# One transformer block on one core: x chunks loaded ahead, ones filled by VectorE, the last values products moved among the first maximum entries

## The chip, the cores and the metric

The kernel runs on one core of a Trainium2 chip. The metric is the device time of one execution in microseconds; a profile of one execution stands beside it. All times in rows are microseconds from the start of the profiled span unless marked ns. PE is TensorE, DVE is VectorE, ACT is ScalarE, POOL is GpSimd, SP is the engine that issues most of the DMAs.

## The reference

The input x is [1, 4096, 256], in float32. One block of a transformer, with layer norms without gain (16 heads of 16, causal):

```python
def attn(x):                       # x [1, 4096, 256]
    q, k, v = (heads(x @ W + b) for W, b in ((Wq, bq), (Wk, bk), (Wv, bv)))
    scores = where(causal, (q @ k.T) / sqrt(16), -1e5)      # per head, 4096 x 4096
    return merge(softmax(scores) @ v) @ Wo + bo
def ffn(x):
    return relu(x @ W1 + b1) @ W2 + b2                       # 256 -> 1024 -> 256
x = x + layernorm(attn(layernorm(x)))
x = x + layernorm(ffn(layernorm(x)))
```

## The kernel before

The sequence is cut into C = 8 chunks of 512 positions (four tiles of 128). There are three stages: projections (to about 108 us), attention (to about 1660 us), output projection and FFN (the rest). Every engine has its own program; semaphores order them. Products that need float32 accuracy are made from high and low halves (`_hi`, `_lo`) in three passes.

**Stage 1.** For each chunk VectorE normalises x (`layer_norm1`: statistics, then ScalarE's `deviation`, then `normalise` into `xn`, lines 985 to 1008), TensorE transposes `xn` into PSUM banks 0 and 1 (`transpose_x`, L713), ScalarE copies it twice (`copy_xT`, L572 and L573), GpSimd takes the low half (`low_xT`, L471). TensorE then makes q and k in four banks (`project_qk`, L723), ScalarE and VectorE take the banks away as high and low parts (`evacuate_qk` L581, `split` L1015), SP stores these four `parts` to a scratch in HBM (`store_parts`, L362) and, one chunk later, loads the stacked rows of the first pair of heads back into `qs[0]` and `ks[0]` (`load_first`, `load_stack`, L379 to L382). TensorE makes v in banks 6 and 7 (`project_v`, L746), and VectorE adds the bias into `vh` (`add_v_bias`, L1021). TensorE's order in a chunk is q and k, transposes of the next chunk, v. On TensorE, ScalarE, VectorE and GpSimd the chunks run in loops of two chunks a turn, with the last two written out.

There are two buffers of x (`x1`), so SP loads chunk c + 2 when chunk c has been normalised, in one queue with its other transfers:

```python
for c in range(C):
    if c + 2 < C:
        sp.wait_ge(xn_ready, c + 1)
        load_x(c + 2, c % 2)
    store_parts(c)
    if c:
        load_first(c - 1)
load_first(C - 1)
```

Rows of ones belong to each of the two key stacks (`ks[0]`, `ks[1]`, 2 x 32 partitions x 4096 each). GpSimd fills all four at the start (L462), and after that the ones of `vh` (L463). SP waits for all of GpSimd's constants before it copies `ident_rows` and `future_rows`.

**Stage 2.** The order is written out in steps. A unit is a pair of heads and a chunk of queries. For each unit TensorE first makes score products (`score_max`, L803, with `hide_future`, L794, on the diagonal) in a ring of two bank pairs (banks 0 to 3), and VectorE takes a row maximum of each entry (`row_max`, L1060). When a unit's last entry is done, the negated maximum is split by GpSimd, transposed by TensorE (`turn_shift`, L827), copied by ScalarE (`copy_shift`, L635) and sent by SP into the query stack as two shift rows (`send_shift`, L393); the steps of that unit can begin then. A step makes the scores again with the shift (`score_exp`, L783), ScalarE takes the exponential (L621), GpSimd masks the diagonal, and TensorE multiplies with `vh` (`values`, L856). Steps are numbered from -PROLOGUE: before step 0 there is one entry a step and nothing else, so PROLOGUE = 20 entries lead; afterwards `entries_at` spreads the entries so that each unit is finished SHIFT_STEPS = 8 before its own steps. There are 1152 steps and 1152 entries.

**Beside that.** The weights of stage 3 lie in `attn_sb`; ScalarE rounds nine pieces of them (`high_weights`, L614) in the first prologue steps, and GpSimd takes their low halves in steps 0 to 8 (L483). These halves share SBUF with `xT_hi`, `xT_lo` and the first stage's weights, so they are written after the last v product.

Of the kernel before, what the change touches and what calls it, by code (L numbers as in the profile page):

```python
# [21 lines left out]
def sandwich_block_kernel(nc, x, Wq, bq, Wk, bk, Wv, bv, Wo, bo, W1, b1, W2, b2, out):  # L22
# [3 lines left out]
    P = 128  # L26
    _, S, D = x.shape
    F = W1.shape[1]
    H = 16
# [42 lines left out]
    PROLOGUE = 20  # L72
    TAIL = 2 * BEHIND + 8
    entries_at, entered = {}, 0.0
# [74 lines left out]
    with ctx:  # L149
# [62 lines left out]


# [28 lines left out]
        x_in = [sem(f"x_in{b}") for b in range(2)]  # L242
# [97 lines left out]
        FIRST_CONSTS, CONSTS = 3, 12  # L340
# [12 lines left out]
        def _(sp):  # L353
            def load_x(c, b):
                sp.dma_start(x1[:, b], tiles(x_v, c)).then_inc(x_in[b], 16)
# [8 lines left out]
            load_x(0, 0)  # L364
            load_x(1, 1)
# [69 lines left out]
        def _(pool):  # L435
# [38 lines left out]
            low_xT(0, 0)  # L474
            with pool.Fori(0, C // 2 - 1) as it:
                for b in range(2):
                    low_xT(it * 2 + b + 1, 1 - b)
            low_xT(C - 1, 1)
# [43 lines left out]
            pool.wait_ge(v_filled, 2 * C)  # L522
# [29 lines left out]
        def _(act):  # L552
# [22 lines left out]
            def evacuate_qk(c, b, it):  # L575
# [22 lines left out]
            def chunk1(c, b, it, last=False):  # L598
                if not last:
                    deviation(c + 1)  # L600
                evacuate_qk(c, b, it)
                if not last:
                    copy_xT(c + 1, 1 - b)

            with act.Fori(0, C // 2 - 1) as it:
                for b in range(2):
                    chunk1(it * 2 + b, b, it)
# [571 lines left out]
```

## Time and profile before

| What | Value |
|---|---|
| median of 3 runs | 1922.38 us |
| lowest and highest of them | 1913.14 and 1929.07 us |
| profiled execution | 1920.78 us, of which the span is 1919.1 us |
| mean granted TensorE clock | 0.98 of full speed |
| busy time: PE, DVE, ACT, POOL | 1808.9, 1564.3, 1352.8, 311.3 us |
| moved by DMA | 61.20 MB |

The profile shows one execution. Busy time of PE is modelled; what ended an idle time stands in square brackets with the length of the idle time.

### The profile page before, as it was taken

The numbers are of one execution on the slowest core, as the hardware profiler recorded it, in microseconds if no ns is written. First come the engines' busy times: TensorE is split into PE (matmuls) and PEld (weight loads), VectorE is DVE, ScalarE is ACT, GpSimd is POOL, SyncE is SP. The second block draws the span as 40 slices with busy tenths as digits, with TensorE's granted clock in tenths as the row PEclk, the third lists the DMA queues.
The fourth block names the chain that finished last, engine by engine and source line by source line (L and its number), as shares of the span: only waits on it lengthen the run. The fifth ranks groups of instructions, "written<-read, shape, count | busy, mean of one in ns | idle before, by whom it ended". The sixth has DMA issues, their size and how long they took to land.

```text
span 1919.1 us, 41632 instructions
## 1 busy us (share of the span) xinstructions
PE 1808.9 (94%) x16576; PEld 866.1 (45%) x16576; DVE 1564.3 (82%) x1891; ACT 1352.8 (70%) x2702; POOL 311.3 (16%) x631
## 2 busy tenths in 40 slices
PE   5889999999999999999999999999999999789997
PEld 4753333334433333344333333443333333478886
DVE  6678999988889999888899998789998776367774
ACT  3436778877778888877788888777888878443542
POOL 5231000001110000012100000121000001133542
PEclk9969999999999999999999999999999999889999
DMA  6731100110011001000100010001000100000000
GB/s 212 250 128 35 26 2 2 39 30 2 2 36 34 2 3 44 24 2 6 41 23 2 11 41 18 3 10 43 18 1 20 49 24 2 1 12 11 22 22 23
DMA packets 45551, 61.20 MB, mean 32 GB/s; under 512 B 8896, under 2 KB 24640, under 8 KB 45376
## 3 DMA queue, kind: packets, MB, share of 16 engines
q1 hardware_dynamic: 36736, 51.01, 8.4%
q10 hardware_dynamic: 8640, 7.74, 1.3%
q8 instruction: 123, 2.02, 0.4%
q14 instruction: 52, 0.43, 0.1%
HBM read 37.10 MB, written 20.97 MB: 30 GB/s over the span
## 4 chain that ended last, share of the span: by engine, by line
PE 80%; DVE 7%; ACT 6%; DMA 3%; issue 2%; SPq 2%; POOL 0%; DVEq 0%; ACTq 0%
PE ps L856 29%; PE ps L783 23%; PE ps L803 11%; PE ps L921 4%; PE ps L939 4%; DVE mx L1060 4%; ACT prob L621 4%; PE ps L836 2%; PE ps L794 2%; ACT acc_s L627 2%; DMA qs<-shift 1%; DMA x<-in_L_attn_x 1%; PE ps L907 1%; PE ps L723 1%; SPq L393 1%
## 5 line engine op out<-in xcount | busy, mean ns | idle before, releaser
L1060 DVE TENSOR_REDUCE mx<-ps 128x2 f32<-128x1024 f32 (+3 forms) x1152 | 1287.7, 1136 | 199.3 <-PE ps L803 148.7
L621 ACT ACTIVATE prob<-ps 128x512 f32<-128x512 f32 (+3 forms) x2304 | 1168.4, 561 | 331.5 <-PE ps L783 303.4
L856 PE MATMUL ps<-prob,vh 128*17 128x256 f32 x8704 | 685.0, 381 | 13.7 <-ACT acc_s L627 13.4
L783 PE MATMUL ps<-qs,ks 50*128 50x512 f32 (+3 forms) x2304 | 610.1, 478 | 21.3 <-ACT prob L621 16.1
L803 PE MATMUL ps<-ks,qs 48*128 48x512 f32 (+3 forms) x2304 | 495.9, 394 | 7.7 <-DVE mx L1060 6.6
L783 PEld LDWEIGHTS ps<-qs,ks 50*128 50x128 f32 x2304 | 248.2, 184 | 520.4 <-ACT prob L621 454.1
L856 PEld LDWEIGHTS ps<-prob,vh 128*17 128x17 f32 x8704 | 144.5, 95 | 320.7 <-ACT prob L621 164.4
L803 PEld LDWEIGHTS ps<-ks,qs 48*128 48x128 f32 x2304 | 242.0, 189 | 22.5 <-DVE mx L1060 19.2
L509 POOL TENSOR_SCALAR_AFFINE_SELECT prob<-prob 128x256 f32<-128x256 f32 x256 | 104.7, 409 | 517.5 <-ACT prob L621 516.2
L537 POOL TENSOR_TENSOR h_lo<-h_raw,h_hi 128x512 fp32r<-128x512 f32 x64 | 91.6, 1441 | 131.8 <-ACT h_hi L673 130.4
L489 POOL CAST negm_hi<-negm 128x8 fp32r<-128x8 f32 x64 | 12.3, 192 | 486.1 <-ACT prob L621 327.2
L516 POOL TENSOR_TENSOR attn_sb<-osum,rden 128x128 f32<-128x128 f32 x64 | 25.8, 403 | 373.2 <-DVE rden L1082 373.2
L794 PE MATMUL ps<-future_rows,ident_rows 64*128 64x128 bf16 x1024 | 81.3, 226 | 0.0
L666 ACT ACTIVATE std<-mv,eps_t 128x4 f32<-128x4 f32 x24 | 7.1, 296 | 89.9 <-DVE mv L991 89.9
L939 PE MATMUL ps<-w_hi,h_hi 128*128 128x256 f32 x256 | 63.7, 287 | 0.0
L939 PE MATMUL ps<-w_lo,h_hi 128*128 128x256 f32 x256 | 62.7, 283 | 0.0
L672 ACT ACTIVATE h_raw<-ps,b_t 128x512 f32<-128x512 f32 x64 | 44.1, 690 | 22.7 <-PE ps L921 19.5
L836 PE MATMUL ps<-identf,acc_s 128*128 128x128 f32 x256 | 42.1, 289 | 12.2 <-DVE mx L1060 10.4
L794 PEld LDWEIGHTS ps<-future_rows,ident_rows 64*128 64x128 bf16 x1024 | 33.9, 98 | 41.6 <-issue 33.9
L939 PEld LDWEIGHTS ps<-w_lo,h_hi 128*128 128x128 f32 x256 | 49.0, 191 | 0.1
L939 PEld LDWEIGHTS ps<-w_hi,h_hi 128*128 128x128 f32 x256 | 48.9, 191 | 0.1
L921 PE MATMUL ps<-xn2T_hi,w_hi 128*128 128x512 f32 x128 | 43.5, 421 | 3.0 <-ACT h_hi L673 1.5
(101 smaller groups left out, 1104.6 us busy)
## 6 DMA issues: line engine op xcount, KB each, us to landing
qk_parts<-parts SPq DMA_DIRECT2D x16, 512.0 KB, 8.3
qk_parts<-qs SPq DMA_DIRECT2D x16, 512.0 KB, 9.5
qs<-qk_parts SPq DMA_DIRECT2D x128, 64.0 KB
ks<-qk_parts SPq DMA_DIRECT2D x128, 64.0 KB
x<-in_L_attn_x SPq DMA_DIRECT2D x8, 512.0 KB, 8.3
qs<-qk_parts SPq DMA_DIRECT2D x128, 32.0 KB
ks<-qk_parts SPq DMA_DIRECT2D x128, 32.0 KB
qs<-shift SPq DMA_DIRECT2D x256, 2.0 KB
```

Of the source, the lines that this page charges most:

```text
L509: g.affine_select(out=block, in_=block, compare_op=ALU.is_ge, fill=0.0, base=0, pattern=[[0, 2], [1, P]], channel_multiplier=-1).then_inc( ...
L537: g.tensor_tensor(h_lo[:, f, :], h_raw[:, f % H_RAW, :], f32(h_hi[:, f, :]), ALU.subtract).then_inc(h_low, 1)
L621: nc.scalar.activation(prob[:, s // 2 % QUADS_IN_RING, h, s % 2, col:CH], bank(EXP_BANK + n % EXP_BANKS)[:, col:CH], ACT.Exp).then_inc(sco ...
L672: nc.scalar.activation(h_raw[:, f % H_RAW, :], bank(4 + f % 2), ACT.Relu, bias=b1_t[:, f:f + 1])
L783: mm(bank(EXP_BANK + n % EXP_BANKS)[:, col:CH], ks[p % 2][row:row + AUG, j * P:(j + 1) * P], qs[p % 2][row:row + AUG, c * CH + col:(c + 1) ...
L794: last = mm(max_bank(e, h)[:, at:at + P], ident_rows[row:row + HALF_P, rows, :], future_rows[row:row + HALF_P, rows, :], start=False, stop ...
L803: last = mm(max_bank(e, h)[:, 0:cols], qs[p % 2][row:row + PROD, i * P:(i + 1) * P], ks[p % 2][row:row + PROD, b * CH:b * CH + cols], star ...
L836: last = tr(bank(2 * (r % RING_SLOTS))[:, t * P:(t + 1) * P], acc_s[:, u % 2, t * P:(t + 1) * P], identf[:, :])
L856: last = mm(bank(ACC_BANK)[group:group + HD + 1, first:end], vh[:, 2 * jq + k, 2 * p + h, :], prob[:, q % QUADS_IN_RING, h, k, first:end], ...
L921: last = mm(bank(4 + f % 2), a[:, k, f * P:(f + 1) * P], b[:, k, :], start=(n == 0), stop=(n == len(passes) - 1))
L939: last = mm(bank(6 + h)[:, (t % 2) * D:(t % 2 + 1) * D], a[:, f, t * P:(t + 1) * P], b[:, f, :], start=(n == 0), stop=(n == len(passes) - 1))
L1060: v.tensor_reduce(mx[:, u % 2, :, t, b], ps[:, at:at + 2, 0:cols], axis=AX.X, op=ALU.max).then_inc(ring_read, 1)
```

## The change

SP's first six transfers are x chunks 0 to 5; chunks 2 to 5 lie in a new view `more_x`, which shares SBUF with `ks[1]`. Chunks 6 and 7 go to the two old buffers when chunks 0 and 1 have been normalised. VectorE fills the ones of `ks[0]` ahead of its first layer norm; GpSimd fills those of `ks[1]` after its last `low_xT`, and SP waits for each where it first writes the stack. The v products of chunks 6 and 7 and their bias additions move into steps -15, -13, -11 and -9. PROLOGUE becomes 16. ScalarE's `high_weights` move from the first prologue steps to steps 0 to 8. SP sends the first shift ahead of the last `load_first`. The loops of stage 1 are written out, and initial increments of semaphores are dropped, with the counts that wait for them.

```diff
-    PROLOGUE = 20
+    PROLOGUE = 16
+    LATE_V = {-PROLOGUE + 1 + 2 * n: (c, h) for n, (c, h) in enumerate((c, h) for c in (C - 2, C - 1) for h in range(2))}
...
+                if b:
+                    with ExitStack() as before_ks1:
+                        more_x = sb("more_x", [P, C // 2, TC, D], life=before_ks1)
                 ks.append(sb(f"ks{b}", [P, S], fp32r, attention))
...
+        x_at = [x1[:, 0], x1[:, 1], *(more_x[:, b] for b in range(C // 2)), x1[:, 0], x1[:, 1]]
...
-        FIRST_CONSTS, CONSTS = 3, 12
+        FIRST_CONSTS, CONSTS = 3, 8
...
@@ block.sync @@
-            load_x(0, 0)
-            load_x(1, 1)
+            for c in range(C - 2):
+                load_x(c)
...
-                    sp.wait_ge(parts_stored[c % 2][n], (c // 2 + 2) * 16)
+                    sp.wait_ge(parts_stored[c % 2][n], (c // 2 + 1) * 16)
...
             for c in range(C):
-                if c + 2 < C:
+                if c < 2:
                     sp.wait_ge(xn_ready, c + 1)
-                    load_x(c + 2, c % 2)
+                    load_x(C - 2 + c)
                 store_parts(c)
+                if c == 1:
+                    sp.wait_ge(ones_ready[0], 2)
                 if c:
                     load_first(c - 1)
+            first_shift = min(shift_at)
+            send_shift(shift_at[first_shift])
             load_first(C - 1)
+            sp.wait_ge(ones_ready[1], 2)
             for s in range(-PROLOGUE, NS + TAIL):
-                if s in shift_at:
+                if s in shift_at and s > first_shift:
                     send_shift(shift_at[s])
...
@@ block.gpsimd @@
-            for b in range(2):
-                for h in range(2):
-                    row = h * HALF_P + HALF_P // 2
-                    constant(g.memset(f32(ks[b][row:row + HALF_P // 2, :]), 1.0))
...
+            for c in range(C):
+                low_xT(c, c % 2)
+            pool.wait_ge(xn_ready, C - 2)
+            pool.wait_ge(xT_low, KD + C * KD)
+            for h in range(2):
+                row = h * HALF_P + HALF_P // 2
+                g.memset(f32(ks[1][row:row + HALF_P // 2, :]), 1.0).then_inc(ones_ready[1], 1)
+            pool.wait_ge(ones_ready[1], 2)
...
-            pool.wait_ge(v_filled, 2 * C)
...
@@ block.scalar @@
-                    act.wait_ge(parts_stored[b][n], (it + 1) * 16)
+                    if c > 1:
+                        act.wait_ge(parts_stored[b][n], c // 2 * 16)
...
-            act.wait_ge(v_filled, 2 * C)
...
-                if 0 <= s + PROLOGUE < len(W3_PIECES):
-                    high_weights(s + PROLOGUE)
+                if s == 0:
+                    act.wait_ge(v_filled, 2 * C)
+                if 0 <= s < len(W3_PIECES):
+                    high_weights(s)
...
@@ block.tensor @@
-            with pe.Fori(0, C // 2 - 1) as it:
-                for b in range(2):
-                    chunk1(it * 2 + b, b)
-            chunk1(C - 2, 0)
-            chunk1(C - 1, 1, last=True)
+            for c in range(C):
+                project_qk(c, c % 2)
+                if c + 1 < C:
+                    transpose_x(c + 1)
+                if (c, 0) not in LATE_V.values():
+                    project_v(c, 0)
+                    project_v(c, 1)
...
                 for e in es:
                     free_entry(e)
                     score_max(e, 0)
                     score_max(e, 1)
+                if s in LATE_V:
+                    project_v(*LATE_V[s])
...
@@ block.vector @@
+            for h in range(2):
+                row = h * HALF_P + HALF_P // 2
+                v.memset(f32(ks[0][row:row + HALF_P // 2, :]), 1.0).then_inc(ones_ready[0], 1)
+            layer_norm1(0)
...
+            for c in range(C):
+                if c + 1 < C:
+                    layer_norm1(c + 1)
+                split(c, c % 2)
+                if (c, 0) not in LATE_V.values():
+                    add_v_bias(c, 0)
+                    add_v_bias(c, 1)
...
+                if s in LATE_V:
+                    add_v_bias(*LATE_V[s])
```

## Rows read from the trace of the kernel before

**Rows 1.** The page, busy time of TensorE's products and weight loads.

```profile
PE 1808.9 (94%) x16576; PEld 866.1 (45%) x16576; DVE 1564.3 (82%) x1891; ACT 1352.8 (70%) x2702; POOL 311.3 (16%) x631
```

**Rows 2.** Timeline, 0 to 22 us: start, length, engine, line, operation, idle before.

```profile
3.17 14.26 POOL L462 MEMSET ks<- 32x4096 f32 x4
...
5.97 1.41 DVE L988 BATCH_NORM_STATS2 st<-x 128x6 f32<-128x256 f32 x4 [5.97 <-DMA x<-in_L_attn_x]
...
9.78 8.89 DVE L995 TENSOR_SCALAR xn<-x,mv,rstd 128x256 f32<-128x256 f32 x4
...
18.59 0.67 DVE L1041 SCALAR_TENSOR_TENSOR w_lo<-attn_sb,w_hi 128x512 fp32r<-128x512 f32 x1
...
19.19 1.21 DVE L1042 TENSOR_TENSOR w_lo<-attn_sb,w_hi 128x1024 fp32r<-128x1024 f32 x1
```

**Rows 3.** Instructions of tile x: shortest, median, longest ns; first and last start.

```profile
L995 DVE TENSOR_SCALAR xn<-x,mv,rstd x32: 404/407/3677, 9.8 to 95.4; 128x256 f32<-128x256 f32 x32
```

**Rows 4.** Chain of waits, 0 to 200 us: start, length, what.

```profile
33.76 5.47 PE ps L723 x24
39.23 0.87 PE ps L713 x8
40.10 2.89 PE ps L746 x24
...
57.38 10.17 DMA x<-in_L_attn_x
...
107.10 10.86 DMA qk_parts<-qs
...
124.35 5.68 DMA qs<-shift
```

**Rows 5.** Timeline of TensorE, 18 to 105 us.

```profile
22.14 1.22 PE L723 MATMUL ps<-xT_hi,w_hi 128*128 128x512 f32 x2 [1.38 <-ACT xT_hi L573]
...
33.59 0.63 PE L723 MATMUL ps<-xT_hi,w_hi 128*128 128x512 f32 x2
...
59.25 1.09 PE L713 MATMUL ps<-identf,xn 128*128 128x128 f32 x8 [1.59 <-DVE xn L995]
...
71.73 1.97 PE L713 MATMUL ps<-identf,xn 128*128 128x128 f32 x8 [3.05 <-DVE xn L995]
...
99.66 0.63 PE L723 MATMUL ps<-xT_hi,w_hi 128*128 128x512 f32 x2
```

**Rows 6.** Timelines of VectorE, TensorE and SP, 104 to 137 us.

```profile
105.59 1.41 DVE L1015 SCALAR_TENSOR_TENSOR qs<-ps,bk_t,qs 128x512 fp32r<-128x512 f32 x2 [1.31 <-ACT qs L581]
...
108.80 3.22 DVE L1060 TENSOR_REDUCE mx<-ps 128x2 f32<-128x256 f32 x4
...
116.42 4.50 DVE L1060 TENSOR_REDUCE mx<-ps 128x2 f32<-128x1024 f32 x4 [0.32 <-PE ps L803]
...
131.57 4.50 DVE L1060 TENSOR_REDUCE mx<-ps 128x2 f32<-128x768 f32 x4 [1.64 <-PE ps L794]
...
124.17 0.38 PE L827 MATMUL ps<-identf,negm_parts 128*16 128x128 f32 x1
...
130.16 0.80 PE L783 MATMUL ps<-qs,ks 50*128 50x512 f32 x2 [2.06 <-DMA qs<-shift]
...
122.42 4.97 SPq L393 DMA_DIRECT2D qs<-shift  x8
```

**Rows 7.** Stretches of 2 us: busy time by engine, then granted clock, DMA share, GB/s.

```profile
110.00:112.00 2.00, 1.01 (x8) 0.40 (x8) 2.00 (x2) 2.00 (x5) 0.00 (x0) 1.00 0.73 269
112.00:114.00 2.00, 1.31 (x8) 1.00 (x10) 1.65 (x4) 0.52 (x2) 0.54 (x3) 0.51 0.23 79
...
152.00:154.00 2.00, 2.00 (x21) 0.72 (x22) 1.23 (x1) 0.98 (x4) 0.78 (x2) 0.75 0.24 59
```

**Rows 8.** A stretch of 4 us at the start, same columns.

```profile
4.00:8.00 4.00, 0.00 (x0) 0.00 (x0) 1.78 (x8) 0.06 (x1) 3.94 (x2) 1.00 1.11 354
```

**Rows 9.** Timeline of ScalarE, 36 to 45 us.

```profile
41.40 0.63 ACT L573 ACTIVATE xT_hi<-ps 128x512 fp32r<-128x512 f32 x1
```

**Rows 10.** Instructions of tile vh: shortest, median, longest ns; first and last start.

```profile
L1021 DVE TENSOR_TENSOR vh<-ps,bv_b x16: 681/692/692, 32.5 to 108.2; 128x512 f32 x12, 128x512 f32<-128x512 f32 x4
```

More of the change, by code:

```diff
@@ L241, in sandwich_block_kernel @@
         w3_in = sem("w3_in")
-        x_in = [sem(f"x_in{b}") for b in range(2)]
+        x_in = [sem(f"x_in{c}") for c in range(C)]
+        ones_ready = [sem(f"ones_ready{b}") for b in range(2)]
         bias_scaled = sem("bias_scaled")
@@ L596, in _ @@
             act.wait_ge(bias_scaled, 1)
-            def chunk1(c, b, it, last=False):
-                if not last:
+            for c in range(C):
+                if c + 1 < C:
                     deviation(c + 1)
[L601 to L607, printed above, removed]
-            chunk1(C - 2, 0, C // 2 - 1)
-            chunk1(C - 1, 1, C // 2 - 1, last=True)
+                evacuate_qk(c, c % 2)
+                if c + 1 < C:
+                    copy_xT(c + 1, (c + 1) % 2)
             def high_weights(n):
@@ L736, in project_qk, with project_v @@
                         products(n, ((w_hi, xT_lo),), False, True).then_inc(qk_filled, 1)
-            def project_v(c, b):
-                for h in range(2):
-                    pe.wait_ge(v_evacuated, c * 2 + h + 1)
-                    for t in (2 * h, 2 * h + 1):
-                        passes = [(x, w, k) for x, w in ((xT_hi, w_hi), (xT_hi, w_lo), (xT_lo, w_hi))
-                                  for k in range(KD)]
-                        for n, (x, w, k) in enumerate(passes):
-                            last = mm(bank(6 + h)[:, (t % 2) * D:(t % 2 + 1) * D], x[:, b, k, t * P:(t + 1) * P],
-                                      w[:, 2, k, :], start=(n == 0), stop=(n == len(passes) - 1))
-                    last.then_inc(v_filled, 1)
-            def chunk1(c, b, last=False):
-                project_qk(c, b)
-                if not last:
-                    transpose_x(c + 1)
-                project_v(c, b)
+            def project_v(c, h):
+                b = c % 2
+                if c:
+                    pe.wait_ge(v_evacuated, c * 2 + h - 1)
+                for t in (2 * h, 2 * h + 1):
+                    passes = [(x, w, k) for x, w in ((xT_hi, w_hi), (xT_hi, w_lo), (xT_lo, w_hi))
+                              for k in range(KD)]
+                    for n, (x, w, k) in enumerate(passes):
+                        last = mm(bank(6 + h)[:, (t % 2) * D:(t % 2 + 1) * D], x[:, b, k, t * P:(t + 1) * P],
+                                  w[:, 2, k, :], start=(n == 0), stop=(n == len(passes) - 1))
+                last.then_inc(v_filled, 1)
             pe.sem_inc(qk_low, SPLITS)
             pe.sem_inc(xT_low, KD)
-            pe.sem_inc(v_evacuated, 2)
             pe.wait_ge(const_ready, FIRST_CONSTS)
@@ L867, in _ @@
                 if s == 0:
[L868 removed]
+                    pe.wait_ge(v_evacuated, 2 * C)
                 q = s // 2 - BEHIND
@@ L1006, in layer_norm1 @@
                 for t in range(TC):
-                    last = normalise(xn[:, t, :], x1[:, b, t, :], t)
+                    last = normalise(xn[:, t, :], x_at[c][:, t, :], t)
                 last.then_inc(xn_ready, 1)
@@ L1016, in split, with add_v_bias @@
                                            ALU.subtract).then_inc(qk_low, 1)
[L1018 to L1035 removed]
+            def add_v_bias(c, h):
+                dve.wait_ge(v_filled, c * 2 + h + 1)
+                v.tensor_tensor(vh[:, c * TC + 2 * h:c * TC + 2 * h + 2, :, 0:HD],
+                                bank(6 + h).rearrange("p (t h d) -> p t h d", t=2, h=H),
+                                twice(bv_b).rearrange("p t (h d) -> p t h d", h=H), ALU.add).then_inc(v_evacuated, 1)
             dve.sem_inc(out_stored, 16)
[L1037 removed]
+            for h in range(2):
+                row = h * HALF_P + HALF_P // 2
+                v.memset(f32(ks[0][row:row + HALF_P // 2, :]), 1.0).then_inc(ones_ready[0], 1)
+            layer_norm1(0)
             dve.wait_ge(w_in, LOADS * 16)
@@ L1043, in _ @@
             v.tensor_scalar(bqs_t[:, :], bq_t[:, :], SCALE, None, ALU.mult).then_inc(bias_scaled, 1)
-            with dve.Fori(0, C // 2 - 1) as it:
-                for b in range(2):
-                    chunk1(it * 2 + b, b, it)
-            chunk1(C - 2, 0, C // 2 - 1)
-            chunk1(C - 1, 1, C // 2 - 1, last=True)
+            for c in range(C):
+                if c + 1 < C:
+                    layer_norm1(c + 1)
[3 more added lines that the diff above has]
+                    add_v_bias(c, 1)
             def row_max(e):
```

37 lines of the change are left out of this document (8 added, 29 removed).

## The prediction

> **What bounds the kernel now.** Read the page's busy shares first: TensorE is busy for 94% of the span [rows 1], so only stretches in which it is idle or slow can give much, and the change touches the first 150 us alone. The order of reading for these is: TensorE's timeline for where one chunk of the first stage follows the other, the chain of waits for what ends each gap, all engines' timeline of the first 20 us, then the prologue and its granted clock.
>
> The first stage has three parts. From 0 to 22 us TensorE waits for the first normalised chunk. VectorE's four normalising instructions take 8.89 us there, although the median of that instruction is 407 ns and the longest of 32 is 3677 ns; GpSimd's four fills of `ks` run from 3.17 to 17.43 us [rows 2, 3]. The long ones lie beside the fills, and I read that as VectorE held up by them.
>
> From 22.14 us on the eight chunks follow. A chunk that waits for nothing takes 5.47 (q and k) + 0.87 (transposes) + 2.89 (v) = 9.23 us of unbroken TensorE work [rows 4]. In chunks 4 to 7 the transposes wait up to 3.05 us for `xn` [rows 5], because x is late: its load is issued behind stores and stack loads in SP's queue and lands 10.17 us after the issue [rows 4]. The q and k products of chunk 7 begin at 99.66 [rows 5] and end at 105.1; I call that moment R.
>
> After R come 2.9 us of v, then the prologue of 20 maximum entries, in which VectorE's row maxima follow one another at 1.13 us [rows 6] and TensorE waits for them, and then a wait of 2.06 us for the first shift: step 0 begins at 130.16 [rows 6]. The granted clock falls from 1.00 (2.4 GHz) to 0.51 (1.2 GHz) at 112 us, after TensorE had been busy for 1.01 of 2 us, and returns between 152 and 154, 22 us into the steps [rows 7].
>
> **Part by part: the start.** GpSimd's fills leave, and two of them go to VectorE ahead of chunk 0. No row shows a VectorE memset. From 512 to 1024 elements its weight split grows by 1.21 - 0.67 = 0.54 us [rows 2], 1.06 ns per element, so 4096 elements cost about 4.4 us and two 8.9. The other bound is a rate twice that, 2.2 us each; GpSimd's own fill, 3.57, lies between. I take 4.4, the nearest VectorE rows. Begun at 0.8, the fills end at 9.7; x was there at 5.97 [rows 2]. From statistics to normalising took 9.78 - 5.97 = 3.8 us, and four undisturbed normalisings cost at most 4 x 0.41 = 1.6, so `xn` is done at 15.1 instead of 18.67: **3.6 us gained**, 8 with the cheap fill, still 3.6 at the full price.
>
> The cover for six x loads at once: they queue 3.15 MB beside 0.92 MB of weights. From 4 to 8 us the queues moved 354 GB/s [rows 8], so all 4.07 MB take 11.5 us and are in by about 14. Even if the weights came last, their rounding on ScalarE (1536 columns, by its 0.63 us for 512 [rows 9] 1.9 us) and splitting on VectorE (0.67 + 1.21 [rows 2]) would end at 17.8, while the first product can start at 22.14 - 3.6 = 18.5: no cost. With the cheap fill the weights would become the limit.
>
> That the two queues share at all is what the Trainium skill says on the page "DMA: Bandwidth & Descriptors", section "Issuing engines are not separate DMA queues": transfers started by different engines run on the same 16 DMA engines and interleave. It speaks against putting six loads first: by it the weights come later, at worst at the 14 us of the bound above, and the sum stays as it is.
>
> **The eight chunks.** Before, from 22.14 to R: 83.0 us. After: chunk 0 keeps its 33.59 - 22.14 = 11.45 [rows 5] (it starts on a slow clock either way); chunks 1 to 5 have x in SBUF long before, 5 x 9.23 = 46.15. Chunk 6 loses its v, but v was also the cover for ScalarE's four copies of the transposed x: transposes begin at 39.23 in a full-speed chunk [rows 4], the copies end at 41.40 + 0.63 [rows 9]. So 5.47 + 2.8, with 0.2 for the hand-over (an estimate) 3.0, and only 0.8 of the 3.8 that transposes and v took is gained. Chunk 7 is 5.47. Sum 71.5: **11.5 us gained**. What is late next is TensorE itself: VectorE's and ScalarE's shares of a full-speed chunk fit in 9.23. x of chunks 6 and 7 is issued as soon as chunks 0 and 1 are normalised, some 50 us ahead of use.
>
> SP's queue is the thing to watch. Its first x loads go out at once; its eight constant copies go after GpSimd's shorter constants, at about 5 instead of 18.5 us. Its new wait for the first shift stands ahead of the eight loads of chunk 7's stack, which unit 7 needs tens of microseconds later. The wait for the second fill is over by then: GpSimd's two fills of `ks1` take 7.1 us from the end of its last x subtraction, about R - 4 to R + 3.
>
> **The prologue.** Sixteen entries lead. TensorE starts e0 at R, but VectorE's split of chunk 7 ends at 107.0 (105.59 + 1.41 [rows 6]), so its first row maximum moves from 108.8 to 107.0: 1.8 gained. The four halves of v give it four additions of 0.69 [rows 10], 2.8 us, and each half holds TensorE for 1.45, against a row maximum of 1.13: some 0.3 uncovered, in place of a former gap as long [rows 6]. Entry 8, read at 116.42 [rows 6], is thus about even (from 1 earlier to 2 later; I take 0.5 later). Its v now costs on VectorE what it cost on TensorE.
>
> Step 0 then follows entry 15 and the second shift's transpose, 124.17 + 0.38 [rows 6] + 0.5 = 125.0, if the first shift is there. It was sent at 122.42, behind the stack loads; now SP waits for its copy alone, which follows entry 7 and so lies near 116, and 1.9 us to the fourth issue plus 5.68 us to its landing [rows 4, 6] give 123.6. So step 0 comes 5.1 us earlier, relative to R. This is partly given back: by the schedule written out from the code, steps 0 to 3 carry 7 entries instead of 5, steps 4 to 11 one more, 12 to 31 one more; from step 31 on both schedules are the same. Four entries at 1.13 us of VectorE are 4.5; against that goes VectorE's idleness before entry 20, 1.64 us [rows 6], of which I count 1.2, since the gaps inside the steps stay. Net 5.1 - 4.5 + 1.2 = **1.8 gained**, between 5 (all hidden in idle time) and 0 (all on the path). The nine roundings of the stage-3 weights, now in steps 0 to 8, cost ScalarE 0.6 us each [rows 9]; ScalarE waits for score products in these steps, since VectorE sets their pace: hidden; without that cover 9 x 0.6 = 5.4 us, which stands in the range.
>
> **Sum.** 3.6 + 11.5 + 1.8 = 16.9. The profiled execution took 1920.78 (span 1919.1, 1.7 around it): 1903.9, so **1904**. The median of the three runs shown is 1922.38, 1.6 above the profiled one.
>
> **Rivals.** *The wait moves to the stores.* Without the x waits a chunk's four stores follow every 9.2 us; SP must let one chunk's stores land (10.86 us for one [rows 4]) before it loads that chunk's stack. For it: that landing is longer than a chunk. Against: a parts buffer is wanted only two chunks on, 18 us. If chunks 3 to 7 each take 1 us more: 1909.
>
> *The clock holds.* The dense v blocks keep TensorE busy in the prologue's first half. If the granted clock stays at 1.00 up to step 12, the 22.6 us of steps at 1.2 GHz shrink to VectorE's 14 entries at 1.13, 15.8: 1897. Against: after the last v TensorE again waits on VectorE for eight entries, the situation in which it fell.
>
> *The clock falls earlier*, in chunk 6's new gap of 2.1 us. For it: after the gap of 3.05 eight transposes took 1.97 us, after that of 1.59 only 1.09 [rows 5], so somewhere between the two lengths the clock gave way. With chunk 7's products at 1.2 GHz, 5 us more: 1909.
>
> *GpSimd's late fill holds VectorE.* By [rows 2, 3] a fill can stop VectorE; 7.1 us at the prologue's start would give 1911. Against: what was stopped there worked from SBUF to SBUF, while the v additions, which read PSUM, keep 681 to 692 ns though GpSimd's subtractions run beside them [rows 10]. The Trainium skill, page "SBUF — State Buffer", section "Who interferes with whom", says that VectorE's `tensor_reduce` never contends with GpSimd on this chip; by that the cost is zero, and no row here shows a row maximum beside a fill.
>
> *Slower: the program comes too slowly.* The loops of the first stage are written out, so TensorE no longer repeats a loop body but runs about 900 instructions once, while the x loads and stores fill the queues. If the engine had to wait for three pieces of its program, each as long in coming as a load there (10.17), it loses some 30 us: 1934. It decides only if a piece takes longer to come than the engine takes to use the one before. Against: all the steps after 108 us run as written out, with TensorE busy throughout.
>
> **Chances.** Forecast 0.58 (its own range 1898 to 1910), clock holds 0.14, stores 0.10, clock falls 0.08, fill holds 0.04, program 0.06. The range runs from 1894 (the clock case, with a cheap fill or less given back) to 1913. One per cent, about what a measurement of this kernel can tell, is 1903.2 against the median, so the forecast lies on the border: 0.26 of its 0.58 and nearly all of the clock case are faster by more, 0.40; same 0.54; slower 0.06.
>
> **What would show it.** Right: normalising of chunk 0 in 1.4 us after two fills of about 4.4; no idle TensorE ahead of the transposes of chunks 1 to 6, chunk starts 9.2 apart; a gap of about 2 us ahead of chunk 7; R near 90; step 0 near 110 with no wait for the shift; step 31 about 17 us earlier. Wrong: fills of another length, transposes that wait for stores or program, a clock at 1.00 or 0.50 in other places than before, step 4 waiting for the second shift.

## The result and the profile after

The changed kernel takes **1904.4 us** (median of 16 executions, 1901.7 to 1923.5) beside 1919.7 for the kernel before (16, 1913.1 to 1931.9): ratio 0.9925, 95% interval 0.9903 to 0.9947. The forecast was 1904, "within 1%" the likeliest class. The profiled execution took 1905.65 (span 1903.9, mean granted clock 0.982) against 1920.78 (span 1919.1, clock 0.980). The size is right; one of the three terms that made it up is not, as the rows show, and part of what made up for it was luck.

The busy shares of the page answer [rows 1]: TensorE makes the same 16576 products, and the span is shorter around them.

```profile
PE 1804.3 (95%) x16576; PEld 865.6 (45%) x16576; DVE 1562.0 (82%) x1893; ACT 1352.6 (71%) x2702; POOL 304.3 (16%) x629
```

**The start.** VectorE's timeline of the first 20 us, against [rows 2]:

```profile
1.82 3.47 DVE L1029 MEMSET ks<- 32x4096 f32 x1 [1.82 <-issue]
6.20 3.47 DVE L1029 MEMSET ks<- 32x4096 f32 x1 [0.91 <-DMA x<-in_L_attn_x]
9.70 1.41 DVE L990 BATCH_NORM_STATS2 st<-x 128x6 f32<-128x256 f32 x4
...
13.52 1.38 DVE L997 TENSOR_SCALAR xn<-x,mv,rstd 128x256 f32<-128x256 f32 x4
```

The fills push the statistics from 5.97 to 9.70, and the four normalisings, no longer beside a GpSimd fill, shrink from 8.89 to 1.38 us. The instructions of tile x say the same for all chunks, against [rows 3] with their longest of 3677 ns:

```profile
L997 DVE TENSOR_SCALAR xn<-x,mv,rstd x16: 405/406/411, 13.5 to 80.0; 128x256 f32<-128x256 f32 x16
```

**The chunks.** TensorE's timeline, 18 to 124 us, against [rows 5] and, for step 0, [rows 6]:

```profile
18.48 1.19 PE L728 MATMUL ps<-xT_hi,w_hi 128*128 128x512 f32 x2 [1.50 <-ACT xT_hi L583]
...
75.79 0.63 PE L728 MATMUL ps<-xT_hi,w_hi 128*128 128x512 f32 x2
...
81.27 1.03 PE L718 MATMUL ps<-identf,xn 128*128 128x128 f32 x8
...
84.28 0.73 PE L728 MATMUL ps<-xT_hi,w_hi 128*128 128x512 f32 x2 [1.97 <-ACT xT_hi L583]
...
89.94 0.33 PE L803 MATMUL ps<-ks,qs 48*128 48x128 f32 x2
...
113.91 0.79 PE L783 MATMUL ps<-qs,ks 50*128 50x512 f32 x2 [5.58 <-DMA qs<-shift]
```

Chunks 1 to 6 start at 29.71, 38.93, 48.14, 57.36, 66.57 and 75.79: 9.22 apart, with no idle time in front of a transpose. Chunk 7 follows chunk 6 after a gap of 1.97, and R is 89.75, 15.35 earlier than before. But step 0 waits 5.58 us for the first shift, where it waited 2.06 [rows 6].

**SP's queue** shows why. Its issues, 83 to 116 us (L369 stores, L386 to L389 loads of a stack, L400 the shift):

```profile
83.51 3.48 SPq L369 DMA_DIRECT2D qk_parts<-parts  x4
87.17 0.81 SPq L386 DMA_DIRECT2D qs<-qk_parts  x1
...
89.97 1.20 SPq L389 DMA_DIRECT2D ks<-qk_parts  x1
...
94.14 3.48 SPq L369 DMA_DIRECT2D qk_parts<-qs  x4
...
103.71 1.01 SPq L389 DMA_DIRECT2D ks<-qk_parts  x1
104.77 2.51 SPq L400 DMA_DIRECT2D qs<-shift  x4
...
111.93 2.49 SPq L400 DMA_DIRECT2D qs<-shift  x4
```

ScalarE had the first shift ready at 99.92:

```profile
99.92 0.27 ACT L639 ACTIVATE shift<-ps 16x128 fp32r<-16x128 f32 x1 [9.05 <-PE ps L827]
```

SP issues without a pause of more than 0.2 us from 83.51 to 104.77. One chunk's four stores and eight stack loads take it 94.14 - 83.51 = 10.63 us here (the same twelve took 9.0 us early on, from 44.26 to 53.26), more than the 9.22 of a chunk, so it falls behind: the stores of chunk 7 are issued 9.9 us after that chunk's first product (84.28), where it was 5.2 before (104.82 after 99.66), and the shift 4.85 us after its copy. The chain of waits runs along this queue and ends in the shift, against 5.68 in [rows 4]:

```profile
103.71 1.01 SPq L389
...
106.70 7.07 DMA qs<-shift
```

**The clock.** Stretches of 2 us, against [rows 7]: a granted clock of 0.63 in two us means that it fell at 104.5, and by 0.83 it returned at 138.7 (112 and 153 before). Of the 34 us of this low stretch 9 lie ahead of step 0 and 25 behind it; in the kernel before it is 18 and 23 of 41.

```profile
102.00:104.00 2.00, 1.05 (x10) 0.54 (x8) 2.00 (x3) 0.00 (x0) 0.00 (x0) 1.00 0.29 82
104.00:106.00 2.00, 1.02 (x4) 0.29 (x2) 1.97 (x4) 0.00 (x0) 0.54 (x3) 0.63 0.18 66
...
138.00:140.00 2.00, 2.00 (x28) 0.69 (x22) 1.06 (x2) 1.01 (x4) 0.95 (x3) 0.83 0.10 29
```

### The profile page after: what moved, and what is told of

Read it like the earlier page. It is cut to its first block, busy times and chain, and to the rows that moved or that the text cites. A ratio compares the mean times of both kernels' runs of the same rounds, so it can differ in the third digit from the quotient of the medians.

```text
span 1903.9 us, 41422 instructions
## 1 busy us (share of the span) xinstructions
PE 1804.3 (95%) x16576; PEld 865.6 (45%) x16576; DVE 1562.0 (82%) x1893; ACT 1352.6 (71%) x2702; POOL 304.3 (16%) x629
## 4 chain that ended last, share of the span: by engine, by line
PE 74%; issue 7%; ACT 6%; DVE 6%; POOL 4%; SPq 2%; DMA 2%; POOLq 0%; ACTq 0%; DVEq 0%
PE ps L856 29%; PE ps L783 23%; PE ps L803 11%; DVE mx L1055 4%; ACT prob L625 4%; POOL h_lo L547 3%; PE ps L836 2%; ACT acc_s L631 2%; PE ps L941 2%; PE ps L794 2%; PE ps L728 2%; DMA qs<-shift 1%; PE ps L923 1%; SPq L400 1%; PE ps L752 1%
## 5 line engine op out<-in xcount | busy, mean ns | idle before, releaser
L856 PE MATMUL ps<-prob,vh 128*17 128x256 f32 x8704 | 684.6, 381 | 13.8 <-ACT acc_s L631 13.5
L547 POOL TENSOR_TENSOR h_lo<-h_raw,h_hi 128x512 fp32r<-128x512 f32 x64 | 91.4, 1438 | 132.1 <-ACT h_hi L678 130.4
L836 PE MATMUL ps<-identf,acc_s 128*128 128x128 f32 x256 | 41.7, 286 | 12.7 <-DVE mx L1055 10.8
```

Source lines behind the costliest of these rows:

```text
L547: g.tensor_tensor(h_lo[:, f, :], h_raw[:, f % H_RAW, :], f32(h_hi[:, f, :]), ALU.subtract).then_inc(h_low, 1)
L836: last = tr(bank(2 * (r % RING_SLOTS))[:, t * P:(t + 1) * P], acc_s[:, u % 2, t * P:(t + 1) * P], identf[:, :])
L856: last = mm(bank(ACC_BANK)[group:group + HD + 1, first:end], vh[:, 2 * jq + k, 2 * p + h, :], prob[:, q % QUADS_IN_RING, h, k, first:end], ...
```

## The experiments

**A yardstick first.** A median here hides differences of a few us, because the low-clock stretch differs in length from one execution to the next. Each execution lists its mean granted clock, and within every kernel the time falls on a line with it: the changed kernel took 1901.72 at 0.986, 1906.25 at 0.981, 1914.46 at 0.976, 1923.54 at 0.969. One common slope for ten kernels (143 executions) is 1.30 us per 0.001 of clock, with a scatter of 1.0 us about the lines; the eleventh kernel is left out, since it adds work, and so is one execution of the kernel before that took 8292 us. So the table gives, beside the measured ratio, the difference from the kernel before *at equal mean clock*, read off these lines, with 95% intervals. It is a comparison of sizes, not a cause: 0.001 of the mean is 3.8 us at the lower clock, so the line charges 0.34 us for each of them, also in the prologue, where VectorE's row maxima set the pace [rows 6] and the clock costs little.

| kernel | median us (executions) | ratio to before, interval | mean clock | at equal clock, us |
|---|---|---|---|---|
| before, in the three sessions of the experiments | 1925.0, 1918.2, 1920.3 (58) | 1 | 0.9790 | 0 |
| changed, first comparison | 1904.4 (16) | 0.9925 [0.9903, 0.9947] | 0.9820 | -9.3 +- 0.5 |
| changed, run again | 1906.6 (12) | 0.9934 [0.9911, 0.9958] | 0.9816 | -10.4 +- 0.6 |
| ks[0] filled by GpSimd | 1903.1 (5) | 0.9899 [0.9858, 0.9939] | 0.9822 | -12.5 +- 0.9 |
| no late v | 1900.9 (4) | 0.9888 [0.9848, 0.9928] | 0.9845 | -12.8 +- 1.0 |
| first shift ahead of two stacks | 1903.1 (6) | 0.9912 [0.9880, 0.9944] | 0.9813 | -13.0 +- 0.8 |
| 20 entries lead | 1903.5 (5) | 0.9903 [0.9861, 0.9944] | 0.9820 | -13.5 +- 0.9 |
| x two chunks ahead | 1913.0 (10) | 0.9996 [0.9953, 1.0038] | 0.9777 | -3.9 +- 0.7 |
| two shifts ahead of stacks | 1902.4 (9) | 0.9906 [0.9867, 0.9945] | 0.9800 | -12.7 +- 0.7 |
| before, ks[1] filled late | 1912.2 (10) | 0.9982 [0.9953, 1.0011] | 0.9786 | -6.3 +- 0.7 |
| four edits together | 1903.0 (8) | 0.9916 [0.9885, 0.9946] | 0.9810 | -15.7 +- 0.7 |

Both runs of the changed kernel together are at -9.8 +- 0.5. By their medians alone none of the variants on the changed kernel but "x two ahead" is told apart from it. The kernel with added work has its numbers in experiment 8.

**One profile each.** The expectations name one more milestone, the copy of unit 4's shift, which is sent in step 36 whether 16 or 20 entries lead; here it is called step 36's copy. When the clock is low is read from stretches of 2 us, from the prologue on:

| kernel | step 0 | clock low | step 36's copy |
|---|---|---|---|
| before | 130.16 | 112.0 to 153.0 | 191.79 |
| changed | 113.91 | 104.5 to 138.7 | 179.81 |
| changed, run again | 113.62 | 104.5 to 138.6 | 179.66 |
| ks[0] filled by GpSimd | 112.02 | 103.6 to 161.6 | 186.07 |
| no late v | 113.32 | 96.8 to 124.1 | 175.30 |
| first shift ahead of two stacks | 107.96 | 103.8 to 134.5 | 176.02 |
| 20 entries lead | 113.23 | 103.6 to 124.1, 127.5 to 137.8 | 175.16 |
| x two chunks ahead | 120.73 | 115.5 to 146.2 | 187.05 |
| two shifts ahead of stacks | 110.26 | 105.2 to 183.8 | 192.58 |
| before, ks[1] filled late | 123.22 | 104.8 to 132.1 | 179.85 |
| work added | 114.80 | 114.6 to 128.2, 131.6 to 158.9 | 186.40 |
| four edits together | 112.45 | 97.9 to 121.8 | 170.50 |

In the kernels with 16 leading entries, step 36's copy follows step 0 by 62 us where 11 us behind step 0 are at the lower clock and by 82 where 73 are: about 0.32 us for each. So a difference at that copy holds the clock's course as well as the edit, and several expectations for it failed (experiments 4 to 8).

**1. Six x loads undone.** Edit, on the changed kernel:

```diff
-            for c in range(C - 2):
+            for c in range(2):
                 load_x(c)
-                if c < 2:
+                if c + 2 < C:
...
-                    load_x(C - 2 + c)
+                    load_x(c + 2)
```

> The changed kernel, but x is loaded two chunks ahead again (chunk c + 2 when chunk c is normalised), each chunk still in its own place. Theory: the x waits were worth most of the gain. They come back ahead of the transposes of chunks 4 to 7 (1.5 to 3 us each), the first q product stays at 18.5, the first maximum entry comes 7 to 10 later than 89.94, step 0 5 to 9 later than 113.91. Rival: the stage was limited by SP's queue of stores and stack loads either way; then the first entry comes less than 4 later.

TensorE's idle time ahead of the transposes is back (its timeline, 28 to 125 us, every row with idle time up to 95):

```profile
55.89 1.09 PE L718 MATMUL ps<-identf,xn 128*128 128x128 f32 x8 [1.76 <-DVE xn L997]
67.73 1.97 PE L718 MATMUL ps<-identf,xn 128*128 128x128 f32 x8 [2.41 <-DVE xn L997]
79.80 1.10 PE L718 MATMUL ps<-identf,xn 128*128 128x128 f32 x8 [1.08 <-DVE xn L997]
91.98 1.97 PE L718 MATMUL ps<-identf,xn 128*128 128x128 f32 x8 [2.74 <-DVE xn L997]
95.25 1.22 PE L728 MATMUL ps<-xT_hi,w_hi 128*128 128x512 f32 x2 [1.30 <-ACT xT_hi L583]
```

The first entry starts at 102.40, 12.5 later than in the changed kernel (7 to 10 were expected), so the loads are the cause of the chunks' gain. But step 0 is at 120.73, without a wait for the shift, only 6.8 later, and the end by 5.9 +- 0.7 at equal clock. The wait for the shift in the changed kernel took the other 5.6.

**2. The start alone, in the kernel before.** Only ks[1]'s fills move behind the last x subtraction (ks[0]'s stay first on GpSimd); nothing else of the change:

```diff
...
-            for b in range(2):
-                for h in range(2):
-                    row = h * HALF_P + HALF_P // 2
-                    constant(g.memset(f32(ks[b][row:row + HALF_P // 2, :]), 1.0))
+            for h in range(2):
+                row = h * HALF_P + HALF_P // 2
+                constant(g.memset(f32(ks[0][row:row + HALF_P // 2, :]), 1.0))
...
+            pool.wait_ge(xT_low, KD + C * KD)
+            for h in range(2):
+                row = h * HALF_P + HALF_P // 2
+                g.memset(f32(ks[1][row:row + HALF_P // 2, :]), 1.0).then_inc(ones_ready, 1)
...
```

> The kernel before with one edit: GpSimd fills the ones of ks[1] after its last x subtraction instead of at the start; ks[0] stays at the start on GpSimd. Theory: fills end at 10.3, vh at 11.3, normalising of chunk 0 is done at 12.1 instead of 18.7, the first q product at 16.2 to 16.6 instead of 22.14, and SP's constant copies and with them the x loads start 7 us earlier, so the first maximum entry comes 5 to 7 earlier than 108.09 and the time falls by 0.2 to 0.35 per cent. Rival: the x waits of chunks 4 to 7 absorb it, and the first entry comes less than 3 earlier.

VectorE's timeline:

```profile
9.87 2.25 DVE L1001 TENSOR_SCALAR xn<-x,mv,rstd 128x256 f32<-128x256 f32 x4
```

GpSimd's two fills end at 10.24, and the four normalisings take 2.25 instead of 8.89: it was the fills beside them that held VectorE. The first product starts at 15.58, 6.6 earlier than before and 2.9 earlier than in the changed kernel. Step 0 comes 6.9 earlier (123.22), the end 6.3 +- 0.7 at equal clock. At equal clock an early gain thus reaches the end nearly whole; the medians alone (ratio 0.9982, interval up to 1.0011) don't show it.

**3. ks[0] filled by GpSimd again**, ahead of its fill of vh, in the changed kernel:

```diff
...
+            for h in range(2):
+                row = h * HALF_P + HALF_P // 2
+                constant(g.memset(f32(ks[0][row:row + HALF_P // 2, :]), 1.0))
             constant(g.memset(vh[:, :, :, HD:HD + 1], 1.0))
...
-            for h in range(2):
-                row = h * HALF_P + HALF_P // 2
-                v.memset(f32(ks[0][row:row + HALF_P // 2, :]), 1.0).then_inc(ones_ready[0], 1)
```

> The ones of ks[0] go back to GpSimd, two fills ahead of its vh fill; the rest is the changed kernel (first q product at 18.48, first maximum entry at 89.94, step 0 at 113.91). Theory: the start gained because two of four fills left GpSimd, not because VectorE does the other two. Two GpSimd fills end near 10.3 and vh near 11.3, normalising of chunk 0 starts at 9.8 and is held up to about 12 to 12.5, the first q product comes at 16 to 16.5, 2 to 2.5 earlier than 18.48, and everything after it as much earlier. Rival: any GpSimd fill at the start holds all four normalising instructions, as in the kernel before; then they take 5 us or more and the first q product comes at 18.5 or later. Limit of both: the last of the first weights and biases lands near 12.2, so no gain beyond 2.5.

The start is better by 1.97 (first product at 16.51). It is not the 2.9 of experiment 2: on VectorE's timeline the weights' rounding now ends last, behind six x loads (ScalarE's begins at 12.73, in experiment 2 at 9.57).

```profile
9.81 2.29 DVE L998 TENSOR_SCALAR xn<-x,mv,rstd 128x256 f32<-128x256 f32 x4
14.42 0.69 DVE L1032 SCALAR_TENSOR_TENSOR w_lo<-attn_sb,w_hi 128x512 fp32r<-128x512 f32 x1 [2.32 <-ACT w_hi L598]
```

In the profiled execution the gain was then lost in chunk 7: the same gap of 1.97, and after it the clock falls (stretches of 2 us), so that the first entry starts at 90.10, no earlier than in the changed kernel; that everything would come as much earlier was expected.

```profile
82.00:84.00 2.00, 1.18 (x3) 0.96 (x4) 0.00 (x0) 0.77 (x2) 2.00 (x2) 0.78 0.80 299
84.00:86.00 2.00, 2.00 (x6) 1.61 (x5) 0.00 (x0) 0.00 (x0) 1.88 (x2) 0.50 1.05 399
```

**4. Late v undone.**

```diff
-    LATE_V = {-PROLOGUE + 1 + 2 * n: (c, h) for n, (c, h) in enumerate((c, h) for c in (C - 2, C - 1) for h in range(2))}
+    LATE_V = {}
```

> The late v products go back into chunks 6 and 7, PROLOGUE stays 16. Queue theory: SP is some 5 us behind at chunk 7 and sends the first shift at 104.77, which sets step 0; then the first maximum entry comes 3.7 later (93.6) but step 0 stays within 1 us of 113.91 and the copy of unit 4's shift within 1.5 of 179.81. Prologue theory: TensorE's and VectorE's work up to entry 15 sets step 0; then it comes 1 to 3.7 later.

```profile
93.00 0.34 PE L803 MATMUL ps<-ks,qs 48*128 48x128 f32 x2
...
113.32 0.79 PE L783 MATMUL ps<-qs,ks 50*128 50x512 f32 x2 [3.86 <-DMA qs<-shift]
```

On TensorE's timeline the first entry is 3.1 later and step 0 is 0.6 earlier: whatever late v gains at the first entry is waited away at the shift. Late v is worth nothing here, and 3.0 +- 1.0 us at equal clock speak against it (four executions, all with the clock at 0.984 or more). Those 3 us are not explained by step 0. In this profile the clock falls at 97, while VectorE's entries set the pace anyway, and is back at 124; with late v it falls at 104.5 and 25 us of the low stretch lie on the steps instead of 11. At 0.32 us each that is the 4.5 us by which step 36's copy comes earlier, an estimate; that this is the reason was not tried by itself.

**5. The first shift ahead of two stacks.** The shift is issued before the stack loads of chunks 6 and 7:

```diff
-                if c:
+                if c and c < C - 1:
                     load_first(c - 1)
             first_shift = min(shift_at)
+            for n in range(SPLITS):
+                sp.wait_ge(parts_stored[0][n], C // 2 * 16)
             send_shift(shift_at[first_shift])
+            load_first(C - 2)
             load_first(C - 1)
```

> SP sends the first shift ahead of the stack loads of chunk 6 too (and of chunk 7 as before). Queue theory: the shift goes out at 100 to 101, right after ScalarE's copy at 99.92, and lands by 109; step 0 comes at 108.5 to 109.5, 4.5 to 5.5 earlier. But two stack loads (11 us) now stand ahead of the second shift, so it goes out near 113 instead of 111.93 and step 4 (122.3) waits for it: unit 4's shift copy within 2 of 179.81, time within 0.2 per cent of the changed kernel. Prologue theory: step 0 moves by less than 1.

TensorE's timeline at steps 0 and 4, then SP's:

```profile
107.96 0.79 PE L786 MATMUL ps<-qs,ks 50*128 50x512 f32 x2
...
118.69 0.79 PE L786 MATMUL ps<-qs,ks 50*128 50x512 f32 x2 [2.16 <-DMA qs<-shift]
```

```profile
99.96 2.52 SPq L400 DMA_DIRECT2D qs<-shift  x4
111.56 2.48 SPq L400 DMA_DIRECT2D qs<-shift  x4
```

The transfer leaves as its copy ends, and step 0 comes 5.95 us earlier with no wait: SP's lag was all of it. What is late next is the second shift, behind sixteen stack loads: step 4 waits 2.16. At the end 3.2 +- 0.9 us are left of it at equal clock.

**6. Two shifts ahead.** As 5, with the second shift ahead of the stack loads of chunks 6 and 7 and the first ahead of those of chunks 5 to 7:

```diff
-                if c:
+                if c and c < C - 3:
                     load_first(c - 1)
-            first_shift = min(shift_at)
+            first_shift, second_shift = sorted(shift_at)[:2]
+            load_first(C - 4)
...
             send_shift(shift_at[first_shift])
+            load_first(C - 3)
+            send_shift(shift_at[second_shift])
+            load_first(C - 2)
             load_first(C - 1)
...
-                if s in shift_at and s > first_shift:
+                if s in shift_at and s > second_shift:
```

> The changed kernel, but the stack loads of chunks 4 to 7 go behind the last stores, the first shift behind that of chunk 4, the second shift behind that of chunk 5; chunks 6 and 7 last. Queue theory: the stores of chunk 7 go out at 89 to 91 instead of 94.14, the first shift near 100 and the second near 108.5, both right after ScalarE's copies; step 0 at 107.5 to 109 with no wait for the shift, step 4 near 116.5 without a wait (118.69 with one in the run that sent only the first shift early). Unit 4's shift copy 3 to 5 earlier than 179.81 if the clock returns at a like step, time 0.15 to 0.3 per cent below the changed kernel. Rival: the loads' own landing is what is slow, so the shift still lands 7 us after its last issue and step 0 is not below 110.

Both waits are gone (shifts issued at 102.27 and 110.66, step 0 at 110.26), some 2 us later than expected. In the profile the clock fell in chunk 6's gap (granted 0.69 and 0.50 at 84 to 88, R some 2 us later for it) and again at 105, to return only at 184. Among the timed executions the mean clock ran from 0.970 to 0.986, the time from 1897.9 to 1920.4. At equal clock it stands where 5 does.

**7. Twenty entries lead.**

```diff
-    PROLOGUE = 16
+    PROLOGUE = 20
```

> PROLOGUE is 20 again, with the rest of the change. Queue theory: the four more entries (1.13 us each on VectorE) fit into TensorE's wait of 5.58 us for the first shift, so step 0 stays at 113.9 (within 0.7), the four entries need not be caught up with later, and the copy of unit 4's shift comes 2.5 to 4.5 earlier than 179.81. Prologue theory: step 0 comes 4 to 5 later (118 to 119), and unit 4's shift copy within 1 of 179.81.

```profile
113.23 0.79 PE L783 MATMUL ps<-qs,ks 50*128 50x512 f32 x2 [1.75 <-DMA qs<-shift]
```

TensorE's timeline: with four more entries ahead of it, step 0 comes not later but 0.7 earlier. They fit into the wait for the shift, which shrinks to 1.75. So the shorter prologue gained nothing at step 0, while the steps after it had four entries more to carry: 3.7 +- 0.9 us at equal clock.

**8. Work added to keep the clock.** Sixty unused bf16 products of 256 columns on TensorE in steps -7 to -1, whose results go nowhere:

```diff
+                if -8 < s < 0:
+                    if s == -7:
+                        pe.wait_ge(v_evacuated, 2 * C)
+                    for _ in range(4 if s < -1 else 36):
+                        mm(bank(ACC_BANK)[:, 0:2 * P], ident_rows[:, 0, :], ident_rows.rearrange("p r n -> p (r n)"),
+                           start=True, stop=True)
```

> The changed kernel with added work that nothing reads: 60 bf16 products of 128x128 by 128x256 on TensorE, into the accumulator's bank, four in each of the steps -7 to -2 and 36 ahead of step 0, where TensorE waits for the shift. Theory that the slow clock costs the first eleven steps some 8 us: the granted clock stays at 1.00 from 104 us on, step 0 stays at 113.9 (within 1), steps 0 to 11 take 15 to 18 us instead of 25, and unit 4's shift copy comes 5 to 9 earlier than 179.81. Rival: the clock falls all the same, or VectorE sets the pace of these steps, and unit 4's copy moves by less than 3.

Median 1904.6 (10), ratio 0.9936 [0.9899, 0.9974]: no gain. Stretches of 4 us:

```profile
108.00:112.00 4.00, 3.81 (x35) 3.15 (x33) 0.96 (x1) 0.15 (x1) 0.00 (x0) 1.00 0.23 71
112.00:116.00 4.00, 1.20 (x6) 0.89 (x6) 0.00 (x0) 1.80 (x3) 0.00 (x0) 0.82 0.16 54
...
156.00:160.00 4.00, 4.00 (x31) 1.24 (x33) 2.23 (x4) 1.29 (x3) 0.40 (x1) 0.63 0.01 2
```

The clock held to 114.5 instead of 104.5 and fell when TensorE again waited for the shift (2.99 ahead of step 0 at 114.80); apart from a short return at 128 to 132 it was back only at 159. Held 10 us longer, it came back 20 us later, and step 36's copy is 6.6 later where 5 to 9 earlier was the theory.

**9. Four edits together**: ks[0] on GpSimd (3), no late v (4), two shifts ahead (6), twenty entries (7), beside the changed kernel once more.

> Four edits together on the changed kernel: ks[0]'s two fills back on GpSimd ahead of the fill of vh, no late V (all 128 V products of chunks 6 and 7 ahead of the first entry again), PROLOGUE 20, and the first two shift transfers ahead of the stack loads of chunks 5 to 7. Theory (SyncE's queue, about 5 us behind at the end of the chunks, took the gain that the prologue was forecast to give, and late V is worth nothing): first q product at 16.0 to 16.6 us, no idle TensorE of 2 us ahead of chunk 7's first q product, first entry at 91 to 92.5, first shift transfer within 1 us of its copy (100 to 102), step 0 at 113 to 116 without a wait for a shift, step 4 without one of over 0.5; median 0.2 to 0.4% under the changed kernel run beside it (1896 to 1901 if that is 1904). Rival (the moment at which the granted clock comes back outweighs all of this, as it did between single executions of the earlier runs): the milestones as above, but the median within 0.15% of the changed kernel's, and the difference at step 36's shift copy set by the stretch at the lower clock.

> The changed kernel once more, nothing edited, beside the kernel with four edits. Theory that the moment at which the granted clock comes back differs from execution to execution: the milestones up to the first entry within 0.3 us of the first profile (18.48, 84.3, 89.9), the first shift transfer at 104 to 106 and step 0 at 112.5 to 115, but the stretch at the lower clock (104.7 to 138.7 in the first profile) begins or ends at least 5 us elsewhere, and step 36's shift copy lies correspondingly off 179.8, by more than 1 us. Rival (the clock's course belongs to the program): the stretch within 2 us of 104.7 to 138.7 and step 36's copy within 0.5 of 179.8.

SP's timeline, TensorE's, and stretches of 2 us of the four edits:

```profile
99.97 2.51 SPq L400 DMA_DIRECT2D qs<-shift  x4
109.43 2.48 SPq L400 DMA_DIRECT2D qs<-shift  x4
```

```profile
92.64 0.33 PE L810 MATMUL ps<-ks,qs 48*128 48x128 f32 x2
...
112.45 0.63 PE L790 MATMUL ps<-qs,ks 50*128 50x512 f32 x2
```

```profile
96.00:98.00 2.00, 0.58 (x10) 0.33 (x8) 1.97 (x4) 0.00 (x0) 0.54 (x3) 0.97 0.61 79
98.00:100.00 2.00, 1.52 (x9) 0.81 (x9) 1.42 (x3) 0.27 (x1) 0.00 (x0) 0.50 0.56 64
...
120.00:122.00 2.00, 2.00 (x14) 0.55 (x12) 1.47 (x2) 1.56 (x3) 1.94 (x5) 0.55 0.23 83
```

The milestones are as expected, apart from the start (16.84, 0.2 late), the first entry (92.64, 0.1 late) and step 0, 0.6 earlier than the low end: both shifts leave within 0.4 us of their copies, no step waits for one, all 20 entries lead, and step 36's copy comes at 170.50 instead of 179.81. The median, 1903.0, is 0.19% under the 1906.6 of the changed kernel beside it, where 0.2 to 0.4% was expected, and the intervals overlap: by medians the better version is not shown. At equal clock it is 5.9 +- 0.8 better, of which the single undoings (2.8, 3.0, 3.0, 3.7) are not a sum, since 4, 6 and 7 share the one wait for the shift.

The changed kernel run again repeats its first profile: step 0 at 113.62 after 5.28 of waiting, step 36's copy at 179.66, the clock low from 104.5 to 138.6. My theory that its course would differ between two profiles fell for these two; the 12 timed executions of that run, from 1901.3 at 0.985 to 1914.5 at 0.976, show that it does differ from execution to execution.

## Why the prediction was right in size, and where it was not

**The start: right, 3.66 for 3.6.** The errors under it cancel, by luck: the row of a fill has 3.47 us, not 4.4, but the first begins at 1.82, not 0.8, and the second only at 6.20. From start to start that is 4.38, the same within 0.01 in all eight profiles with these fills, also with only two x loads ahead (experiment 1); what fills the 0.91 between them stays open. The statistics begin at 9.70 where 9.7 was foreseen. That the six x loads cost the weights nothing held only because the fills were the limit: with these off VectorE, `w_hi` is late and about 0.9 of 2.9 us is lost (experiment 3 against 2).

**The chunks: right, 11.7 for 11.5.** 71.27 us from 18.48 to R at 89.75, where 71.5 was worked out; the gap ahead of chunk 7 is 1.97 for 2.1. Experiment 1 ties it to the x loads.

**The prologue: wrong.** The step that failed is "if the first shift is there ... now SP waits for its copy alone". The copy was there at 99.92, 10.2 after R as worked out (116 against 105.1 is 10.9), but SP was not: its issues had come to 10.63 us per chunk, against chunks of 9.22. I had called SP's queue the thing to watch and looked only at what stands behind the new wait, not at the issue time of what stands ahead of it. The trace before has it: on SP's timeline the stores of chunk 7 and the eight loads behind them take from 104.82 to 115.37, 10.55 us.

```profile
104.82 3.45 SPq L362 DMA_DIRECT2D qk_parts<-qs  x4
...
114.36 1.01 SPq L382 DMA_DIRECT2D ks<-qk_parts  x1
```

The rival "the wait moves to the stores" named the right queue and the wrong place: no chunk waited for stores or their landing; the issue itself was late, and the price fell on step 0. Step 0 came 24.2 after R instead of 25.1, so 0.9 of the 5.1 were gained; with the shift sent in time (experiment 5) it came 18.5 after R, where 19.9 was worked out.

With 4.5 owed for the four entries and 1.2 for idle time got back, the term becomes -2.4 instead of +1.8. The two profiles measure -3.4: R is 15.35 earlier, step 0 16.25, step 36's copy 11.98, where about 17 was forecast for step 31. ScalarE's timelines, before and after:

```profile
191.79 0.25 ACT L635 ACTIVATE shift<-ps 16x128 fp32r<-16x128 f32 x1
```

```profile
179.81 0.25 ACT L639 ACTIVATE shift<-ps 16x128 fp32r<-16x128 f32 x1
```

So 4.3 went back behind step 0, for the 3.3 worked out. At equal clock the end has 9.8, which is 5.6 less than R has; but that comparison takes the 9 us more of low clock that the kernel before has in its prologue for time lost, which by an estimate (0.34 us each) hides 3.0 of the gain.

**Why the sum still held.** At equal clock the change gains 9.8 +- 0.5, not 16.9. The executions of the changed kernel had a mean clock higher by 0.0028 +- 0.0020 than those of the kernel before, at 1.30 us per 0.001 another 3.7, and together 13.5 is the difference of the means (1920.5 and 1907.0); the medians of the first comparison differ by 15.3 because of how these 32 executions fell. So the forecast of 1904 was met partly by a gain that it didn't contain. In the two profiles part of this gain has a place far behind the change. By the changed kernel's shift copy at 358.35 the gain is 12.5 of the final 15.2 us; 3.0 more come from a second fall of the clock near 385, which among the twelve profiles only that of the kernel before has (stretches of 4 us):

```profile
384.00:388.00 4.00, 3.79 (x25) 1.30 (x26) 2.52 (x3) 2.76 (x7) 0.00 (x0) 0.64 0.23 75
388.00:392.00 4.00, 4.00 (x28) 1.49 (x27) 2.45 (x4) 1.64 (x4) 0.40 (x1) 0.51 0.17 61
```

The shift copies of the kernel before at 370.82 and 404.82 lie 34.00 apart, the same two 31.00 in the changed kernel and at most 31.29 in the other profiles. How often that fall happens one profile of a kernel doesn't tell. Kernels with x six ahead have 0.9816 on average (65 executions), those with x two ahead 0.9788 (78): the dense chunks seem to favour the clock, but which stretch that comes from is not settled.

**The rivals.** *The clock holds*: half of it happened. With the late v TensorE stayed busy, and the clock fell 15 us after R instead of 7, but it returned at the same distance from R (49 us against 48): the low stretch became shorter only ahead of step 0, and the steps won nothing by it. *The clock falls earlier*, in chunk 6's gap: not in either profile of the changed kernel, but in those of experiments 3 and 6, each with the same gap of 1.97. In three more profiles with that gap (experiments 5, 7 and 8) it held at 1.00, so the gap's length alone doesn't decide it. *GpSimd's late fill holds VectorE*: no. The fill ran from 85.97 to 93.06; two row maxima beside it, from 91.64, took 1.01 us, and the same two alone took 1.01 before (from 108.80). The rule in the Trainium skill ("SBUF — State Buffer", "Who interferes with whom") says that this instruction never contends with GpSimd on trn2, and these rows agree. *The program comes too slowly*: no idle time of TensorE between 29.71 and 81.27. *The weights' rounding*: 0.52 us of one of nine shows on the chain of waits, at 129.23; the others are hidden, as argued.

## What to carry to other kernels

Removing waits from a stage shortens its period for every queue that serves it: add up the issue time per period on the DMA-issuing engine (here 10.6 against 9.2) before counting on anything that queues behind it. A shorter lead (16 entries for 20, v pushed behind) is worth something only if what ends the lead is the lead itself; here it was a transfer, and the work would have fitted under it. And where the clock wanders between executions, compare times at equal mean clock too, and look where the low stretches lie: this change reads as 15.3 by medians, 12.0 at step 36 of two profiles and 9.8 at equal clock.

## What the runs showed of the hardware that I had not expected

- In the changed kernel a stack load's issue on SP took 0.31 to 0.65 us while the queues were quiet, and up to 1.20 us in or just behind stretches with a DMA share above 1.0 (1.17 at 88.75, where 88 to 90 us has 1.12; 0.42 at 91.20, where 90 to 92 has 0.19). Some of 1.01 lie where the share was low again (93.08), so the share alone doesn't set it; no run here changed it by itself.
- Two fills of 32 x 4096 fp32 took VectorE 7.85 us (1.82 to 9.67, rows of 3.47 with 0.91 between them) and GpSimd 7.07 to 7.09.
- After its fall around the prologue the clock came back for good between 24 us (four edits) and 78 us (experiment 6) later, with TensorE busy for most of that time; what decides it stays open.
